# Softmax sums in four 32-column quarters of the array instead of two 64-column halves

**Profile.** The page is one execution under the profiler, slowest core; times in us unless marked ns, Lnnn a source line. Parts: engine busy times, 40 slices in busy tenths (PEclk is TensorE's granted clock), DMA queues, the critical chain, the costliest instruction groups (busy, mean ns, idle before and its releaser), DMA issues.

```text
span 2146.5 us, 43419 instructions; the slowest of 8 cores (2126.6 to 2146.5 us)
## 1 busy us (share of the span) xinstructions
PE 1865.5 (87%) x15364; PEld 1005.6 (47%) x15364; DVE 1404.6 (65%) x1927; ACT 1008.2 (47%) x1156; POOL 839.7 (39%) x617
## 2 busy tenths in 40 slices
PE   4979998788878888888888858699999999999997
PEld 2334443455545555555555635244444444444443
DVE  7657774776777777877788756365555665555553
ACT  3155563476767777777777746222222222221221
POOL 4425543673573677777867565000000000000000
PEclk9899998799999999999999979899999999999999
DMA  8598987534434242425243431122322223223111
GB/s 263 165 260 256 261 235 196 145 116 141 115 102 153 65 145 74 137 83 145 79 127 96 106 87 37 51 60 50 69 50 50 64 50 64 50 60 59 35 35 49
DMA packets 186522, 235.34 MB, mean 110 GB/s; under 512 B 127294, under 2 KB 149438, under 8 KB 177982
## 3 DMA queue, kind: packets, MB, share of 16 engines
q1 hardware_dynamic: 162236, 129.79, 22.5%
q10 hardware_dynamic: 13824, 67.12, 10.8%
q0 software_dynamic: 10256, 35.66, 6.2%
HBM read 175.67 MB, written 33.78 MB: 98 GB/s over the span
## 4 chain that ended last, share of the span: by engine, by line
PE 61%; DVE 12%; DVEq 8%; issue 7%; DMA 5%; POOLq 2%; ACT 2%; POOL 2%; ACTq 1%; SPq 0%
PE lp L1534 12%; PE dp L1548 10%; PE mp L1391 8%; PE kqp L1303 6%; PE ob L1478 6%; DVE pm L1090 5%; PE ob L1487 5%; PE st L1443 4%; PE vp L1317 3%; PE st L1432 3%; PE cp L1519 2%; DVEq L1182 2%; DMA wsg<-wdt 2%; DVEq L1156 1%; DVEq L1170 1%
## 5 line engine op out<-in xcount | busy, mean ns | idle before, releaser
L893 ACT ACTIVATE pT<-st 128x1024 bf16<-128x1024 f32 x512 | 512.1, 1023 | 252.2 <-PE st L1443 202.3
L1090 DVE TENSOR_REDUCE pm<-mp 128x2 f32<-128x1024 f32 (+2 forms) x384 | 437.7, 1140 | 105.4 <-PE mp L1391 50.9
L1391 PE MATMUL mp<-kS,qS 64*128 64x512 bf16 (+3 forms) x1280 | 311.2, 363 | 137.9 <-DVE pm L1090 96.4
L1095 DVE TENSOR_REDUCE pm<-mp 128x1 f32<-128x512 f32 (+1 forms) x384 | 260.8, 679 | 100.8 <-PE mp L1391 76.9
L921 ACT ACTIVATE sgb<-lp,sgu 128x512 f32<-128x512 f32 x128 | 87.8, 687 | 478.5 <-PE lp L1534 478.5
L1432 PE MATMUL st<-fold,ones 64*128 64x512 bf16 (+1 forms) x1152 | 283.2, 378 | 17.2 <-ACT pT L893 10.5
L1443 PE MATMUL st<-qS,kS 64*128 64x256 bf16 (+1 forms) x2304 | 283.3, 270 | 0.9 <-issue 0.9
L1534 PE MATMUL lp<-wgS,xqT 128*128 128x512 fp8e4 x1024 | 244.5, 382 | 37.1 <-DVE hbuf L1223 30.5
L1223 DVE SCALAR_TENSOR_TENSOR hbuf<-lp,sgu,sgb 128x512 f32<-128x512 f32 x128 | 95.7, 749 | 249.8 <-PE lp L1534 249.2
L740 POOL TENSOR_SCALAR rs<-mv 128x1 f32<-128x1 f32 x32 | 6.9, 215 | 640.6 <-DVE mv L1157 640.6
L1534 PE MATMUL lp<-wuS,xqT 128*128 128x512 fp8e4 x1024 | 243.8, 381 | 0.0
(11 more groups left out here) (143 smaller groups left out, 2627.8 us busy)
## 6 DMA issues: line engine op xcount, KB each, us to landing
wsg<-wdt ACTq DMA_DIRECT2D x64, 512.0 KB, 4.0
xin<-x SPq DMA_DIRECT2D x32, 512.0 KB, 9.4
wab<-wgt ACTq DMA_DIRECT2D x16, 1024.0 KB, 7.9
wab<-wut ACTq DMA_DIRECT2D x16, 1024.0 KB, 8.0
wst<-wgt POOLq DMA_DIRECT2D x32, 512.0 KB, 4.6
wst<-wut POOLq DMA_DIRECT2D x32, 512.0 KB, 4.4
kt<-ro SPq DMA_DIRECT2D x32, 256.0 KB, 7.1
vt<-vst SPq DMA_DIRECT2D x8, 1024.0 KB, 10.1
```

Source lines behind the costliest of these rows:

```text
L893: e.activation(pT[:, pb:pb + 1024], st[:, pa:pa + 1024], AF.Exp, scale=0.125).then_inc(s_exp, 1)
L1090: e.reduce_max(bass.AP(pm, po, [[64, 128], [8, 2]]), bass.AP(mp, 0, [[1536, 128], [512, 2], [1, wid]]), axis=AX).then_inc(v_mx, 1)
L1095: e.reduce_max(pm[:, po:po + 1], mp[:, 1024:1024 + wid], axis=AX).then_inc(v_mx, 1)
L1391: i = e.matmul(mp[:, o:o + w], qS[b][lo:hi, s * 128:(s + 1) * 128], kS[b][lo:hi, ko:ko + w], start=(hf == 0 or half == 1), stop=(not tail) ...
```

**Starting point.**

- median of 3 runs: 2141.68 us (2137.66 to 2143.32)
- the profiled execution: 2148.05 us, span 2146.5 us on its slowest core
- TensorE (PE) busy: 1865.5 us, 87%
- TensorE weight loads (PEld): 1005.6 us, 47%
- VectorE (DVE) busy: 1404.6 us, 65%
- ScalarE (ACT) busy: 1008.2 us, 47%
- GpSimd (POOL) busy: 839.7 us, 39%
- chain that ended last: PE 61%, DVE 12%, DVE's sequencer 8%, issue 7%, DMA 5%

**Computes.**

```python
# layer 0, b = 4, s = 4096, H = 16 heads, D = 64, hidden 1024, inner 4096
qkv = jnp.einsum('bsh,hf->bsf', x, wqkv).reshape(b, s, 3, H, D)
q, k, v = (qkv[:, :, 0], qkv[:, :, 1], qkv[:, :, 2])
q = rope_alternate(q, pos)
k = rope_alternate(k, pos)
q = q / jnp.sqrt(jnp.float32(D)).astype(q.dtype)
logits = jnp.einsum('bqhd,bkhd->bhqk', q, k)
causal = jnp.where(jnp.tril(jnp.ones((s, s), dtype=bool))[None, None], 0.0, NEG_INF).astype(logits.dtype)
probs = jax.nn.softmax(logits + causal, axis=-1)
ctx = jnp.einsum('bhqk,bkhd->bqhd', probs, v).reshape(b, s, H * D)
return jnp.einsum('bsf,fh->bsh', ctx, wo)
...
x = x + _layernorm(_L0_attn_ref(_layernorm(x, axis=-1), L0_attn_wqkv, L0_attn_wo), axis=-1)
# _L0_ffn_ref: silu(bitlinear(x, w_gate)) * bitlinear(x, w_up), then bitlinear with w_down;
# bitlinear rounds activations to 8 bits by row and weights to -1, 0, 1
x = x + _layernorm(_L0_ffn_ref(_layernorm(x, axis=-1), L0_ffn_w_gate, L0_ffn_w_up, L0_ffn_w_down), axis=-1)
```

**Change tried.** For head pairs 0 to 6 the ones matmuls write 32 rows of `ob` each instead of 64: head `a` and key tile `hf` have a column quarter of their own at 64a + 32hf, so the sums of the two key tiles stay apart. Four rows instead of two go to HBM for each head pair. They come back as two loads of 32 columns, VectorE adds the two halves and takes the reciprocal. Head pair 7 keeps its two column halves.

```diff
--- before.py
+++ after.py
@@ -166,7 +166,7 @@
     qt_h = nc.dram_tensor("qt", [1024, 2048], BF16, kind="Internal")
     vt_h = nc.dram_tensor("vt", [1024, 4096], BF16, kind="Internal")
     ctx_h = nc.dram_tensor("ctx", [128, 8 * NT], BF16, kind="Internal")
-    den_h = nc.dram_tensor("den", [8 * 2, 2048], F32, kind="Internal")
+    den_h = nc.dram_tensor("den", [8 * 4, 2048], F32, kind="Internal")
     rec_h = nc.dram_tensor("rec", [8 * 2, 2048], F32, kind="Internal")
     w_in = [wg_h, wu_h, wd_h]
 
@@ -217,7 +217,7 @@
     pT = sbuf(esM, "pT", [128, NPT * 1024], BF16)
     ev = sbuf(esM, "ev", [128, 2 * 4096], F32)
     ctb = sbuf(esM, "ctb", [128, 2048], BF16)
-    dn = sbuf(esM, "dn", [128, 64], F32)
+    dn = sbuf(esM, "dn", [128, 96], F32)
     fold = sbuf(esM, "fold", [128, NF * 256], BF16)
     mt = sbuf(esM, "mt", [128, NM * 128], F32)
     pm = sbuf(esM, "pm", [128, 2 * 32], F32)
@@ -495,21 +495,23 @@
             b = hp % 2
             e.wait_ge(s_ev, 8 * hp + 8)
             e.dma_start(
-                den_h.ap()[2 * hp:2 * hp + 2, :],
-                bass.AP(ev, b * 4096 + 2048, [[64 * 8192, 2], [1, 2048]])
+                den_h.ap()[4 * hp:4 * hp + 4, :],
+                bass.AP(ev, b * 4096 + 2048, [[32 * 8192, 4], [1, 2048]])
             ).then_inc(d_den, 16)
             e.wait_ge(d_den, 16 * (hp + 1))
-            e.dma_start(
-                dn[:, 0:32],
-                bass.AP(den_h, hp * 4096, [[32, 128], [1, 32]])
-            ).then_inc(d_dn, 16)
+            for hf in range(2):
+                e.dma_start(
+                    dn[:, hf * 32:(hf + 1) * 32],
+                    bass.AP(den_h, hp * 8192 + hf * 2048,
+                            [[4096, 2], [32, 64], [1, 32]])
+                ).then_inc(d_dn, 16)
 
         def spread_rec(hp):
             b = hp % 2
             e.wait_ge(v_rec, hp + 1)
             e.dma_start(
                 bass.AP(rec_h, hp * 4096, [[32, 128], [1, 32]]),
-                dn[:, 32:64]).then_inc(d_rec, 16)
+                dn[:, 64:96]).then_inc(d_rec, 16)
             e.wait_ge(d_rec, 16 * (hp + 1))
             for a in range(2):
                 e.dma_start(
@@ -1116,10 +1118,13 @@
                                 ALU.subtract).then_inc(v_nm, 1)
 
         def invert(hp):
-            e.wait_ge(d_dn, 16 * (hp + 1))
+            e.wait_ge(d_dn, 32 * (hp + 1))
             if hp > 0:
                 e.wait_ge(d_rec, 16 * hp)
-            e.reciprocal(dn[:, 32:64], dn[:, 0:32]).then_inc(v_rec, 1)
+            e.reduce_sum(dn[:, 64:96], bass.AP(dn, 0, [[96, 128], [1, 32],
+                                                       [32, 2]]), axis=AX)
+            e.drain()
+            e.reciprocal(dn[:, 64:96], dn[:, 64:96]).then_inc(v_rec, 1)
 
         def normalize_tail(u):
             o, d = 4096 + u * 256, 4096 + 2048 + u * 256
@@ -1484,11 +1489,19 @@
             for hf in range(2):
                 for a in range(2):
                     po = pb + (2 * a + hf) * w
-                    m = e.matmul(
-                        ob[64 * a:64 * a + 64, 256 + c0:256 + c0 + w],
-                        onesb[:], pT[:, po:po + w], start=False,
-                        stop=(i == 2 * u + 1 and hf == 1),
-                        skip_group_check=True)
+                    if hp < 7:
+                        d = 64 * a + 32 * hf
+                        m = e.matmul(
+                            ob[d:d + 32, 256 + c0:256 + c0 + w],
+                            onesb[:, 0:32], pT[:, po:po + w], start=False,
+                            stop=(i == 2 * u + 1), skip_group_check=True,
+                            tile_position=(0, d))
+                    else:
+                        m = e.matmul(
+                            ob[64 * a:64 * a + 64, 256 + c0:256 + c0 + w],
+                            onesb[:], pT[:, po:po + w], start=False,
+                            stop=(i == 2 * u + 1 and hf == 1),
+                            skip_group_check=True)
             m.then_inc(t_pv, 1)
 
         ev0 = 0
```

**Effect.** Slower: a run takes 1.1% more time than it did.

| | before | after |
|---|---|---|
| median | 2142.64 us (lowest 2137.66) | 2167.07 us (lowest 2165.43) |
| ratio after / before | | 1.0113, 95% interval 1.0088 to 1.0139 |
| the profiled execution, slowest core | 2148.05 us, span 2146.5 us | 2165.43 us, span 2163.9 us |
| from the first to the last matmul with the values, mean of 8 cores | 937.8 us | 967.3 us |

The kernel became slower by 24 us (1.13% of 2142.64; by the interval 19 to 30). The last row of the table comes from the start times of the matmuls with the values on each core of the two traces: the attention stage is 29.5 us longer, more than the whole difference, so the time is in the stage that the change touches.

The account below looks back on a forecast made before the run. TensorE, busiest in the attention stage, was taken to bound the kernel. Each couple loses 0.33 us against 0.22 won: 28 us over 252 couples, some three quarters felt, 21 us, giving 2163 us, range 2108 to 2186.

Parts of the forecast that it names:

- Four quarters run together: Sums in the attention stage: all four quarter matmuls run at once, taking 0.11 us off each full-width step, at most 52 us.
- A change of column width costs as much as one from row halves to column halves: Between values and sums on TensorE: each change exposes 0.10 to 0.12 us; three new ones a couple, 0.33 us.
- The sum: Attention stage, per couple: 0.33 us lost against 0.22 us won, so 0.11 us lost in each of 252 couples.
- TensorE term: Attention stage: 0.11 us lost in each of 252 couples, 28 us of TensorE work.
- Three quarters of it reach the end: Attention stage: the path feels some three quarters of the 28 us, 21 us, as VectorE's maxima end the rest.
- The rest of the change weighs nothing: VectorE's extra addition and the second small load come seven times and were said to weigh nothing.
- The other side: Attention stage: the kernel gets faster because changes of column width cost nothing or little; chance of faster 0.29.
- The strongest case for a faster kernel: Attention stage: half to quarter columns costs nothing, three quarters to nine tenths of 52 us come off, about 2098 us.
- a weaker one: Attention stage: a partial cost of 0.05 us a change leaves a small gain, about 2130 us.

**Why the prediction was right.**

The forecast was 2163 us, slower, and the kernel took 2167.07 us.

**Main cause.** The tile shape is the part of the array that one matmul takes, rows x columns: 64 x 128 for scores, 128 x 64 for values, and for the sums 128 x 64 before and 128 x 32 after. TensorE loads no weights ahead over a change of this shape, also when only the column width changes (64 to 32 and back) and all 128 rows stay in use. Each such change exposes 0.11 to 0.12 us. Two steps are worked off together as a couple: scores, then values, sums, values, sums. With the sums in quarter columns a couple has three more changes, five in place of two, which is more than the four matmuls side by side give back: values and sums of a full couple took 0.34 + 0.22 + 0.22 + 0.22 = 1.00 us before and 0.34 + 0.22 + 0.34 + 0.22 = 1.12 us after. Two runs show it from both sides. With the same quarter columns, but the values of both steps first and then the sums of both, so that two of the five changes fall away, the kernel took 2122.85 us, 19.5 us less than before (ratio 0.9909, 0.9885 to 0.9934). With 32-column sums that still ran only two at a time, which keeps all the changes of shape and wins nothing, it took 2208.04 us, 65 us more (ratio 1.0303, 1.0269 to 1.0337).

**Four quarters run together: right.** The forecast took half of 0.22 us off each four sums. Put behind one another in one shape, eight quarter sums took 0.33 us, 0.22 us of it columns, against 0.44 us for eight in halves.

**A change of column width costs as much as one from row halves to column halves: right.** The forecast carried 0.10 to 0.12 us, seen between scores and values, over to a change that no row showed. In the trace after, the weight loads stand idle for 0.20 us ahead of each group of sums, where before they followed without a gap. The Trainium skill, TensorEngine Tiling (Array Packing), Key Properties, says that changing the tiling mode, not just the tile, drains TensorE. The traces here agree as far as time goes, with 0.11 to 0.12 us exposed at each change of the column width alone; the drain itself they do not show.

**The sum: its TensorE term was too small.** The forecast lost 0.11 us in each of 252 couples, 28 us. In the seven head pairs, 196 couples are full and lose 0.12 us, but 56 end on the diagonal, where the quarters win less because the second step has half the columns. There the four groups took 0.34 + 0.22 + 0.23 + 0.17 = 0.96 us against 0.34 + 0.22 + 0.11 + 0.11 = 0.78 before, 0.18 us more. Together that is 196 x 0.12 + 56 x 0.18 = 34 us.

**Three quarters of it reach the end: near in size, its reason not shown.** The forecast let VectorE's row maxima absorb a quarter of the loss. The time grew by 24 us, 0.7 of 34, and by the interval anything from 0.56 to 0.89. The traces of all 8 cores show where. From the first matmul with the values to the first one of head pair 7, which is the same work in both kernels, the mean went from 806.4 to 837.9 us: 31.5 of the 34 us arrive there. Without TensorE's idle time it went from 700 to 733 us, as counted, at nearly the same granted clock (0.986 and 0.983). TensorE's waits for the maxima did not shrink (86.0 us before, 88.1 after), so nothing shows that VectorE took up a part. These are one execution of each kernel, and the mean span of the cores lay between 2126 and 2134 us in other executions of the kernel before, so the 31.5 us are uncertain by some us. The rest of the difference between these two executions lies outside these head pairs: in the kernel after, attention began 1.6 us earlier, head pair 7, which keeps its column halves, took 2.0 us less, and the part behind its last matmul with the values 2.8 us less. The forecast had no such term, and that its share fits is in part luck.

The other kernels do not give one fixed share either. Grouping the quarter-column sums by two steps saves 0.11 us in a full couple (0.56 + 0.33 = 0.89) and 0.05 in a diagonal one (0.45 + 0.28 = 0.73), 24 us, and 19.5 arrived against the kernel before, but only 14 against column halves in the same order. The 32-column sums two at a time add 0.34 and 0.33 (1.34 and 1.11 us), 85 us, and 65 arrived; here the waits for the maxima did shrink, from 86.0 to 79.5 us, which is a third of what is missing. What takes the rest stays open.

**The rest of the change weighs nothing: right, as far as it can be told.** With the longer way of the sums through HBM and VectorE's addition alone, and the sums in column halves, the kernel took 2138.95 us, ratio 0.9981 (0.9956 to 1.0006). It costs nothing, and may give a little back: in this kernel too head pair 7 and the part behind it were 2.9 us shorter each than in the kernel before. No run shows why.

**The other side.** The strongest case for a faster kernel, 2098 us, had free changes of column width, and a weaker one, 2130 us, changes at 0.05 us. Both fell with the second values of a couple, which took 0.34 us in place of 0.22. The order of work alone is not what helps the grouped kernel: column halves in that order gave a ratio of 0.9974 (0.9947 to 1.0002).

What stays open is what fills the 0.11 to 0.12 us: whether TensorE first has to run empty, or only the load of the new weights (93 ns for a quarter in the records) cannot be hidden. No run here separates the two.

**What to carry to other kernels.**

Count the changes of tile shape on TensorE, rows and columns alike, before you pack small matmuls more tightly; here each cost 0.11 to 0.12 us, as much as the four quarters of 256 columns won. Packing pays when several groups of one shape stand together: the same quarter columns lost 24 us alternating with the values and gained 19.5 us grouped by two steps (14 us against halves in that order). In a trace, look for the idle time of the weight loads ahead of a group, and for chain steps longer than the columns of the group need.

**What the runs showed of the hardware that was not expected.**

A change of tile shape costs the same 0.11 to 0.12 us whether two or four matmuls run in the new shape, and whether 256 or 128 columns follow. In the kernel with 32-column sums two at a time the groups of sums took 0.32 to 0.33 us for 2 x 256 columns and 0.22 us for 2 x 128; four at a time, behind a change, they took 0.22 us for 256 columns and 0.17 us for 128.
